# W_base split at the end of the selection, an own order for the second phase's first steps, and interleaved chains on VectorE

## The edit

The W_base split moves from steps 0 and 1 of the selection to its end. Its source rows land in `keys[2]`, its float16 rows in `x_in[0]`, both free by then. ScalarE scales each part in place and copies it to float16 (two operations for one), and GpSimd makes the low rows in place of VectorE. Three parts are in loop step 8, four behind the loop, one behind the last sums. On VectorE the end of the key search takes turns with the first steering, and the steering of batch b with that of batch b-1 (`end_key_beside_steer`, `steer_beside_steer`): the same operations, each behind one of the other chain. GpSimd's second fold waits until the level of a later batch is set. TensorE turns the next keys before x. For the second phase, the first two context tiles are loaded and their high parts made during the selection, the context has two landing buffers and the gate two tiles, the gates of tiles 0 to 5 use a PSUM area of their own, and steps 0 to 2 have an own order on each engine (`ramp`). From step 3 on the order is that of before.

```diff
+def halves(t):
+
+    return t[:, :].bitcast(F16).rearrange("p (h n) -> p h n", h=CH)
...
+        x_in, c_in = ([[sb(f"{n}_in{j}{h}", [P, D]) for h in range(CH)] for j in range(2)] for n in ("x", "c"))
+        v_c_in = x_in[1]
+        v_hi = [halves(c_in[0][0]), halves(x_in[0][0])]
+        v_lo = [halves(c_in[0][1]), halves(x_in[0][1])]
+        k_hi, k_lo = (c_in[1][h][:, :].bitcast(F16).rearrange("p (u c) -> p u c", u=DC) for h in range(CH))
+        q_c_loaded = sems("q_c_loaded")
+        v_hi_ready, v_lo_ready, k_turned = sem("v_hi_ready"), sem("v_lo_ready"), sem("k_turned")
...
+        b_in = [keys[(B - 3) % 3][:, 4 * s:4 * s + 4, :].rearrange("p u c -> p (u c)") for s in range(2)]
+        b_hi_rows, b_lo_rows = ([halves(x_in[B % 2][h])[:, s, :] for s in range(2)] for h in range(2))
...
-        BASE_IN = {(0, 0): (0,), (0, 2): (1, 2), (0, 3): (3,), (1, 0): (4,), (1, 1): (5,), (1, 2): (6,), (1, 3): (7,)}
...
-            load_base(0)
             for n in range(4):
                 load_weights(n)
...
-            load_x(1)
-            for o in range(DC):
-                turn_base(o)
-                if o + 2 < DC:
-                    load_base(o + 2)
-                if o == 2:
-                    load_keys(2)
             sp.dma_start(env["br_bc"][:, :], env["br0"].partition_broadcast(P)).then_inc(small_in, 16)
             sp.dma_start(env["bias_bc"][:, :], env["b_base"].partition_broadcast(P)).then_inc(small_in, 16)
             sp.dma_start(bn[:, 0:1], env["bn_gamma"].partition_broadcast(P)).then_inc(small_in, 16)
             sp.dma_start(bn[:, 1:2], env["bn_beta"].partition_broadcast(P)).then_inc(small_in, 16)
+            load_x(1)
+            load_keys(2)
...
+            sp.wait_ge(masked, B - 2)
+            sp.wait_ge(proven, B - 2)
+            load_base(0)
+            load_base(1)
+            for o in range(DC):
+                turn_base_hi(o)
+                turn_base_lo(o)
+                if o + 2 < DC:
+                    load_base(o + 2)
+                if o == 3:
+                    sp.wait_ge(x_normed, CH * B)
+                    for h in range(CH):
+                        sp.dma_start(v_c_in[h][:, :], ctx_in[0, h * P:(h + 1) * P, :]).then_inc(q_c_loaded[h], 16)
...
-                act.wait_ge(aimed[b % 2], 5 * (b // 2) + i + 1)
+                act.wait_ge(aimed[b % 2], 4 * (b // 2) + i + 1)
...
-                    act.wait_ge(b_lo, o - 1)
-                act.activation(b_hi_rows[o % 2][:, :], b_in[o % 2], ACT.Copy, scale=WS).then_inc(b_hi, 1)
+                else:
+                    act.wait_ge(x_normed, CH * (B - 1))
+                act.activation(b_in[o % 2], b_in[o % 2], ACT.Copy, scale=WS).then_inc(b_scaled, 1)
+                act.wait_ge(b_scaled, o + 1)
+                act.activation(b_hi_rows[o % 2], b_in[o % 2], ACT.Copy).then_inc(b_hi, 1)
...
-                    for o in BASE_IN.get((b, place), ()):
-                        base_hi_part(o)
+                    if (b, i) == (B, 2):
+                        for o in range(3):
+                            base_hi_part(o)
...
+            for o in range(3, 7):
+                base_hi_part(o)
...
+            base_hi_part(7)
+            act.wait_ge(c_turned, 4 * B)
+            for h in range(CH):
+                act.wait_ge(q_c_loaded[h], 16)
+                act.activation(v_hi[0][:, h, :], v_c_in[h][:, :], ACT.Copy).then_inc(v_hi_ready, 1)
...
                 pool.wait_ge(folding, 3 * b + 1)
+                pool.wait_ge(leveled, b + 2)
                 pool.tensor_tensor(fold[:, :, 0:64], fold[:, :, 0:64], fold[:, :, 64:128], ALU.add).then_inc(folding, 1)
...
+            def base_lo_part(o):
+                pool.wait_ge(b_hi, o + 1)
+                if o >= 2:
+                    pool.wait_ge(b_lo_turned[o % 2], 16 * (o // 2))
+                pool.tensor_tensor(b_lo_rows[o % 2], b_in[o % 2], b_hi_rows[o % 2], ALU.subtract).then_inc(b_lo, 1)
...
                     scale_and_shift(b - 1)
+                    if b == B:
+                        base_lo_part(0)
+                        base_lo_part(1)
                     normalise(b - 1)
+                    if b == B:
+                        base_lo_part(2)
                 if real(b - 2) and b - 2 < B - 1:
                     gather(b - 2)
+            for o in range(3, DC):
+                base_lo_part(o)
...
                     sum_x(b - 1)
-                    turn_x(b - 1)
                 if real(b + 1):
                     turn_keys(b + 1, (2, 3))
+                if real(b - 1):
+                    turn_x(b - 1)
 
...
             def last_pass(b):
+                dve.sem_inc(leveled, 1)
                 for u in range(DC):
                     last = dve.tensor_scalar(above[:, u, :], keys[b % 3][:, u, :], level[:, u:u + 1], None, ALU.is_ge,
                                              ALU.add, accum_out=count[:, u:u + 1])
                 link(last)
-                dve.sem_inc(aimed[b % 2], 1)
 
...
+            def end_key_beside_steer(q, b):
+
+                j = b % 3
+                o = off[j][:, :]
+                hold(dve.tensor_tensor(steps_down[:, :, :], near[:, :, 0:7], near[:, :, 1:8], ALU.is_gt))
+                picked = hold(dve.tensor_tensor(pick[:, :, :], order[:, :, :].broadcast_to([P, DC, 7]),
+                                                rank[:, :].unsqueeze(2).broadcast_to([P, DC, 7]), ALU.is_equal))
+                dve.wait_ge(counted[b % 2], 4 * (b // 2) + 1)
+                missed = hold(dve.tensor_scalar(o, signs[j][:, :], 0.5, C / 2.0 - AIM, ALU.mult, ALU.add))
+                after(picked)
+                dve.scalar_tensor_tensor(steps_down[:, :, :], steps_down[:, :, :], 1.0, pick[:, :, :], ALU.mult, ALU.mult,
+                                         accum_out=n_good[:, :]).then_inc(proof, 1)
+                after(missed)
+                squared = hold(dve.tensor_tensor(far[j][:, :], o, o, ALU.mult))
+                picked = hold(dve.tensor_tensor(pick[:, :, :], pick[:, :, :], near[:, :, 0:7], ALU.mult))
+                hold(dve.reciprocal(back[j][:, :], o))
+                after(squared)
+                going = hold(dve.scalar_tensor_tensor(go[j][:, :], far[j][:, :], NEAR_ENOUGH, o, ALU.is_gt, ALU.mult))
+                after(picked)
+                keyed = hold(dve.tensor_reduce(last_key[:, :], pick[:, :, :], AX_X, ALU.add))
+                after(going)
+                dve.scalar_tensor_tensor(lower[j][:, :], go[j][:, :], first_gain[:, :], lower[j][:, :], ALU.mult,
+                                         ALU.add).then_inc(aimed[b % 2], 1)
+                after(keyed)
+
+            def steer_beside_steer(b, p):
+
+                j, k = b % 3, p % 3
+                o, w = off[j][:, :], off[k][:, :]
+                after(made["n"])
+                dve.wait_ge(counted[b % 2], 4 * (b // 2) + 2)
+                missed = hold(dve.tensor_scalar(o, signs[j][:, :], 0.5, C / 2.0 - AIM, ALU.mult, ALU.add))
+                dve.wait_ge(counted[p % 2], 4 * (p // 2) + 4)
+                missed_p = hold(dve.tensor_scalar(w, signs[k][:, :], 0.5, C / 2.0 - AIM, ALU.mult, ALU.add))
+                after(missed)
+                hold(dve.tensor_tensor(far[j][:, :], o, o, ALU.mult))
+                bent = hold(dve.scalar_tensor_tensor(bend[j][:, :], o, -1.0, back[j][:, :], ALU.mult, ALU.mult))
+                after(missed_p)
+                hold(dve.tensor_tensor(far[k][:, :], w, w, ALU.mult))
+                bent_p = hold(dve.scalar_tensor_tensor(bend[k][:, :], w, -1.0, back[k][:, :], ALU.mult, ALU.mult))
+                after(bent)
+                hold(dve.scalar_tensor_tensor(go[j][:, :], far[j][:, :], NEAR_ENOUGH, o, ALU.is_gt, ALU.mult))
+                bent = hold(dve.tensor_scalar(bend[j][:, :], bend[j][:, :], 1.0, LEAST_BEND, ALU.add, ALU.max))
+                after(bent_p)
+                hold(dve.scalar_tensor_tensor(go[k][:, :], far[k][:, :], NEAR_ENOUGH, w, ALU.is_gt, ALU.mult))
+                bent_p = hold(dve.tensor_scalar(bend[k][:, :], bend[k][:, :], 1.0, LEAST_BEND, ALU.add, ALU.max))
+                after(bent)
+                hold(dve.reciprocal(bend[j][:, :], bend[j][:, :]))
+                going = hold(dve.tensor_scalar(go[j][:, :], go[j][:, :], first_gain[:, :], None, ALU.mult))
+                after(bent_p)
+                hold(dve.reciprocal(bend[k][:, :], bend[k][:, :]))
+                going_p = hold(dve.tensor_tensor(go[k][:, :], go[k][:, :], gain[k][:, :], ALU.mult))
+                after(going)
+                going = hold(dve.tensor_tensor(go[j][:, :], go[j][:, :], bend[j][:, :], ALU.mult))
+                after(going_p)
+                going_p = hold(dve.tensor_tensor(go[k][:, :], go[k][:, :], bend[k][:, :], ALU.mult))
+                hold(dve.reciprocal(back[j][:, :], o))
+                after(going)
+                dve.tensor_tensor(lower[j][:, :], lower[j][:, :], go[j][:, :], ALU.add).then_inc(aimed[b % 2], 1)
+                after(going_p)
```

(176 more changed lines are left out.)

145 lines of the change are left out of this document (60 added, 85 removed).

## The computation

```python
def reference(x, ctx_4096, ...):
    # per (batch, d): the 154 largest of the 256 rows of ctx form a mask; two gates from
    # max and mean over the rows, a 7-tap convolution along d and a batch norm
    x = x + _L0_xattn_ref(_layernorm(x), ctx_4096, ...)
    # 8 experts of rank 16, all weighted by a softmax router
    x = x + _L0_ffn_ref(_layernorm(x), ...)
    # softmax(LN(x) @ ctx^T) @ ctx
    x = x + _L1_xattn_ref(_layernorm(x), ctx_4096)
    # x @ W_base^T + b_base, plus the top 2 of 8 experts of rank 16
    x = x + _L1_ffn_ref(_layernorm(x), ...)
```

## Where the time went without the edit

| | |
|---|---|
| median of 3 runs | 722.32 us (720.47 to 723.08) |
| the profiled execution | 724.25 us, its span 722.5 us |
| busy: TensorE, VectorE, ScalarE, GpSimd | 509.3, 516.4, 403.2, 192.5 us |
| first and last mask write of the selection | 84.5 and 265.5 us |
| first gate of the second phase | 284.7 us |
| ScalarE busy from 40 to 70 us | 29.97 of 30 us |
| VectorE busy from 130 to 160 us | 28.80 of 30 us |
| TensorE busy from 310 to 340 us | 9.78 of 30 us, granted clock 0.56 |
| TensorE busy from 460 to 660 us | 198.7 of 200 us, granted clock 1.00 |

### Its profile

One profiled execution on the slowest core, in us unless ns is written; L12 is line 12 of the kernel. 1 busy time (PEld: TensorE's weight loads), 2 busy tenths in 40 slices (PEclk: granted clock), 3 DMA queues, 4 the chain that ended last, 5 costly groups with the idle time before them and its releaser, 6 DMA issues. The chain is left out here.

```text
span 722.5 us, 10383 instructions
## 1 busy us (share of the span) xinstructions
PE 509.3 (70%) x3202; PEld 349.0 (48%) x3202; DVE 516.4 (71%) x1564; ACT 403.2 (56%) x1017; POOL 192.5 (27%) x265
## 2 busy tenths in 40 slices
PE   5136175456345513324569999999999999999997
PEld 4026175456245513313345665556655665565543
DVE  3836598997899995636658777877778787666441
ACT  4389678888889313653556456554565544533210
POOL 1010243242153300122223234332343322422110
PEclk9999985555555555556779999999999999999999
DMA  8588816303100001348365775976859759483421
GB/s 313 127 212 181 227 52 146 119 1 119 59 0 2 1 1 65 109 88 203 75 145 131 174 162 132 199 153 170 156 141 191 160 133 160 118 158 49 88 59 58
DMA packets 182482, 87.36 MB, mean 121 GB/s; under 512 B 170752, under 2 KB 170752, under 8 KB 182416
## 3 DMA queue, kind: packets, MB, share of 16 engines
q1 hardware_dynamic: 182272, 86.09, 50.4%
q10 hardware_dynamic: 144, 0.52, 0.2%
HBM read 40.45 MB, written 8.39 MB: 68 GB/s over the span
## 5 line engine op out<-in xcount | busy, mean ns | idle before, releaser
L291 ACT ACTIVATE compared<-keys,lower 128x256 bf16<-128x256 f32 x256 | 126.0, 494 | 28.1 <-DVE lower L627 21.6
L831 PE MATMUL bank<-base_hi,nf_hi 128*128 128x512 f16 x256 | 97.1, 379 | 2.6 <-DVE resid L1218 2.6
L831 PE MATMUL bank<-base_hi,nf_lo 128*128 128x512 f16 x256 | 97.1, 379 | 0.0
L831 PE MATMUL bank<-base_lo,nf_hi 128*128 128x512 f16 x256 | 97.1, 379 | 0.0
L478 PE MATMUL sums_ps<-ones,xn 128*128 128x1 f32 x256 | 55.7, 352 | 27.1 <-DVEq L697 22.2
L478 PEld LDWEIGHTS sums_ps<-ones,xn 128*128 128x128 f32 x256 | 55.2, 332 | 27.7 <-issue 22.7
L1218 DVE SCALAR_TENSOR_TENSOR resid<-bank,resid 128x512 f32<-128x512 f32 x64 | 41.5, 681 | 26.8 <-PE bank L831 26.8
L1054 POOL TENSOR_TENSOR resid<-resid,bias_bc 128x1024 f32<-128x1024 f32 x16 | 37.7, 2359 | 69.1 <-ACT nf_hr L881 69.1
L1162 ACT ACTIVATE gate<-mask,coef,dcoef 128x128 f32<-128x128 uint8 x128 | 50.8, 481 | 8.3 <-PE turned_ps L1087 7.6
L1087 PE MATMUL turned_ps<-ident,gate 128*128 128x128 f32 x128 | 22.1, 330 | 38.0 <-DVE nl_lr L886 27.6
L291 ACT ACTIVATION_READ_ACCUMULATOR compared<-keys,lower 128x1 f32 x256 | 48.0, 187 | 0.0
(11 more groups left out here) (218 smaller groups left out, 1521.7 us busy)
## 6 DMA issues: line engine op xcount, KB each, us to landing
x_in<-in_x_dram SPq DMA_DIRECT2D x16, 512.0 KB, 5.1
resid<-in_x_dram SPq DMA_DIRECT2D x16, 512.0 KB, 4.1
q_c_in<-in_ctx_dram SPq DMA_DIRECT2D x16, 512.0 KB, 3.9
out_dram<-resid SPq DMA_DIRECT2D x16, 512.0 KB, 3.2
c_in<-in_ctx_dram SPq DMA_DIRECT2D x15, 512.0 KB, 5.6
shut<-in_L_ffn_W_base_dram SPq DMA_DIRECT2D x8, 512.0 KB, 4.2
c_in<-in_ctx_dram ACTq DMA_DIRECT2D x1, 512.0 KB, 4.8
cruc<-in_L_ffn_A_dram SPq DMA_DIRECT2D x1, 512.0 KB, 9.4
```

What stands on the lines that cost most here:

```text
L291: last = act.activation(compared[b % 2][:, u, :], keys[b % 3][:, u, :], ACT.Sign, bias=lower[b % 3][:, u:u + 1], accum_out=signs[b % 3][:, ...
L831: last = pe.matmul(acc, w, m, start=(first and n == 0), stop=(final and n == len(pairs) - 1))
```

## On the chip

The kernel now needs 6.8% less time.

The changed kernel takes 672.76 us (median of 4 runs, 670.31 to 675.43) against 722.17 us (720.47 to 723.08) of before on the same chip: ratio 0.9319, interval 0.9279 to 0.9359, 49 us less. The forecast was 679 us, 660 to 702. The profiled execution's span is 673.6 us, 48.9 us shorter than before.

A forecast was written before the change was run, and what follows sets the result against it. VectorE and ScalarE together pace the selection, waits pace the second phase's filling, and TensorE is full behind it. Selection net 18 us (9 plus 12 less 3) and filling 25: 722 less 43 gives 679 us, range 660 to 702.

The forecast's parts named there:

- The start: Selection's steps 0 and 1: moving the W_base split away from a full ScalarE and from VectorE saves 9 us.
- The steps of the selection: Seven steps between masks: taking turns hides small operations' latency and disturbs them less, 1.7 us a step, 12 in all.
- The end: End of the selection: ScalarE and GpSimd have room for the split, but its chain may hold up some 3 us.
- The filling of the second phase: Second phase up to step 3's router exponential: context wait gone, gates no longer queued, earlier first exponential; net 25 us.
- up to the first exponential: Start of the second phase, ahead of the first router exponential: 4 us saved.
- the wait for context data: Filling, between the router exponentials of steps 0 and 3: a wait of 8.81 us goes, as data is loaded earlier.
- gates that no longer queue for one PSUM area: Filling of the second phase: gates no longer queue behind normalised rows, about 4 us a step saved.
- The rival: Selection's end: eight parts at 4.5 us or more end after the tail, second phase 30 us later; 724 us, same 0.03.

## Review

### Why the total was right and its terms were not

- **The start.** The prediction took ScalarE for full in the selection's first two steps, counted the W_base split there as work, and expected 9 us from moving it. The first mask came 26.5 us earlier. The step that failed is the reading of a full engine as the whole cost: the window read, 40 to 70 us, showed 29.97 of 30 us busy, but from 20 to 40 us ScalarE was busy for 4.97 us only and stood 12.67 us before one part. With the split left out of the kernel before, the first mask is at 58.6 us against 84.5, and the time 697.88 against 723.33 us. With the split's work left in and its loads and transposes taken out, the first mask is at 73.4 us: 11.1 us are the chain of loads through two buffers, and 14.8 us are the split's work and the waits between the engines that share it, with about 8 us of high parts and a wait of ScalarE of 9.68 us for VectorE's low rows in the trace, which overlap in part with other work. Splitting one part a place later moved the first mask by 1.7 us only, as the same chain then held in five places.
- **The steps of the selection.** The forecast was 12 us from hiding small operations' latency and from fewer stretched ones; the seven steps gave 11.1, and that is luck: the first five gave 15.1, and the last two lost 4.0 to the moved split. The division was wrong too. With the chains one behind the other again the changed kernel took 678.28 us: taking turns is worth about 5 us. Without GpSimd's wait ahead of its second fold it took 682.11 us. The prediction expected fewer stretched operations, but not from this wait, which is worth about 8 us: it takes three folds per step away from three short VectorE operations (1.16, 0.70 and 0.43 us where undisturbed ones take about 0.17). The page "SBUF — State Buffer" of the Trainium skill, section "SBUF: two separate sides", says that the port pair which VectorE and GpSimd share is an exclusive lock held for a whole instruction, where VectorE's operation is of a kind that uses it, as one with two inputs in SBUF; the trace agrees, with VectorE's 128x8 operation from 97.42 to 98.58 us ending just after GpSimd's fold at 98.55.
- **The end.** The prediction allowed 3 us for the split at the selection's end, from the idle time of ScalarE and GpSimd. From the last mask to the first gate it was 4.3 us, but that hid the rest: with the split left out there the changed kernel took 659.90 us and its first gate came 13.4 us earlier. Of these, 8.4 us lie ahead of the last mask: GpSimd's low parts of 2.1 us hold short VectorE operations for 2.06 and 2.15 us, and in the last two steps VectorE was busy 7.7 us longer for the same instructions, and idle no longer. The other 5.0 us lie in the tail, where ScalarE waited 5.95 us for a part ahead of its last sums. Idle time on GpSimd was no room, because VectorE, which paced these steps, paid for it.
- **The filling of the second phase.** Forecast 25 us, measured 15.7: 3.0 us up to the first exponential (forecast 4), and 12.7 us over three steps (forecast 21). Step 0 became 8.8 us shorter (23.46 to 14.62), which is the size of the wait for context data; but in the kernel before, with that wait moved out of the way alone, step 0 became 3.2 us shorter and the whole 4.6 us, so the rest of step 0 needs the new order too. The term that was too large is the 4 us a step for gates that no longer queue for one PSUM area: steps 1 and 2 gave 0.5 and 3.4 us. Some 2 of the 3.4 belong to this one execution of the kernel before, as step 2 took 26.96 us in it and 24.5 to 24.6 in four other runs with the same second phase. TensorE's wait for that area (20.6 us in three places) did go, but the steps were not paced by it alone: in the changed kernel their chain goes on through projection, product, statistics and normalised rows, one after the other, where TensorE waited 12.4 us in three places for the low part of the first expert product (6.8 us in one place before).
- **The rival.** The prediction's strongest other way was that the split's eight parts, at 4.5 us or more each, end after the tail, hold the second phase back by 30 us and make the time 724 us. The parts took longer than that, about 6.2 us each from 195.3 to 245.1 us, but the last low part was done 6 us ahead of the first gate. By the first gates the split cost 13.4 us there, of the 22.9 that leaving the start gave, so moving it is worth 9.5 us net (some 12 by the times).

The main cause of the 49 us is the shorter selection, which brings the first gate 33.3 us forward. The W_base split no longer holds up the start (22.9 us at the first gate, 25.4 by the time) and costs 13.4 us at the end, which leaves 9.5; the other 23.8 us lie between the two kernels without the split, above all in steps whose short VectorE operations GpSimd's folds no longer hold and whose chains take turns. The second phase fills faster by the remaining 15.7. Undoing the turns, GpSimd's wait and TensorE's order one at a time moved the first gate by 5.4, 7.3 and 1.4 us, and the last mask, where the distance is 23.3 us, by 5.1, 11.6 and 2.0. So 9.7 us at the first gate and 4.6 at the last mask are assigned to no single part. Parts that act together may hold them, and so may the signal that VectorE no longer gives behind its last counting, for which ScalarE had waited 5.0 us and TensorE 17.1 us in the kernel before; neither was tried. The forecast total was near by luck: a start too small by 17 us stood against a filling too large by 9.

### What to carry to other kernels

Before an engine's load is called the cost of a piece of work, look at the windows ahead of the full one for the wait that the same work causes: a two-buffer chain that crosses three engines and one queue cost 11.1 us here, beside 14.8 for the work and its other waits. Work moved to an idle engine is free only if it stands beside operations of the busy engine that it doesn't hold; for GpSimd beside VectorE, the place matters more than the amount. Leave a moved piece out of both kernels, so that what it costs at the new place is seen, and not only what it saves at the old one.

### What the hardware showed beyond expectation

- A VectorE operation on 128x8 elements took 9.90 us when GpSimd zeroed 16 tiles of 128x1024 float16 in a row (0.95 us each): it did not get in between two of them.
- Not every VectorE operation is held: the comparison with a sum on 128x256 elements kept its 0.47 us beside GpSimd's fold of 1.28 us, while a 128x8 operation beside the same fold took 1.16 in place of 0.17 us.
- The hold goes the other way too. GpSimd's power on 128x2 elements, 0.69 us in one step of the changed kernel, took 2.69 us in another, and ended 0.56 us behind VectorE's operation on 128x2048 elements of 2.28 us:

```profile
101.24 2.69 POOL L417 TENSOR_TENSOR rstd_x<-ve,minus_half 128x2 f32<-128x2 f32 x1
...
101.09 2.28 DVE L695 SCALAR_TENSOR_TENSOR shut<-above,keys 128x2048 f32<-128x2048 bf16 x1
```
